# Summing the states of a first scan with adding DMAs instead of identity matmuls

## The diff under test

For rounds 0 to 6 GpSimd issues one adding DMA for each product, which adds it to u in SBUF; each waits for the one before. TensorE no longer adds these products: in round 7 it puts the summed u into the banks and adds the last two products. In every round, VectorE's product with B of the second state waits for all adds of the rounds before, and the product with C of the first state waits for the add that last read its buffer.

```diff
+        y_moved = sem("y_moved")
...
+            def product_added(g, i):
+
+                if g == i == 0:
+                    pool.wait_ge(ud_done, EC)
+                else:
+                    pool.wait_ge(y_moved, 16 * (g * GH + i))
+                pool.wait_ge(hc_done[i], g + 2)
+                nc.gpsimd.dma_start(u, hc_first[i], accum_op=ALU.add).then_inc(y_moved, 16)
+
+            for g in range(TC - 1):
+                for i in range(GH):
+                    product_added(g, i)
             key_rms(G_FIRST * 2, 0, first_columns(1, 3))
...
                 if s is FIRST_SCAN and i == 0:
                     dve.wait_ge(hc_done[i], g + 1)
+                elif s is FIRST_SCAN:
+                    if g:
+                        dve.wait_ge(y_moved, 16 * g * GH)
                 else:
                     dve.wait_ge(y_added, s * DS + g * GH + i + 1)
...
                     dst = hc_first[i]
-                    if i == 0:
-                        dve.wait_ge(y_added, g * GH + 1)
+                    if i == 0 and g:
+                        dve.wait_ge(y_moved, 16 * (g * GH - 1))
...
                 dve.wait_ge(stage_used[i], TC // 2)
+            dve.sem_inc(y_added, (TC - 1) * GH)
             gate_y(0)
...
+            def y_start():
+
+                pe.wait_ge(y_moved, 16 * (TC - 1) * GH)
+                for e in range(EC):
+                    mm(y_first[e][:], ident[:], u[:, e], True, True)
...
-            pe.wait_ge(ud_done, EC)
-            for e in range(EC):
-                mm(y_first[e][:], ident[:], u[:, e], True, True)
             for h in range(GH):
                 first_sums(1, h)
             for r in range(TC):
                 units = round_units(r)
-                if r == 0:
+                for h in range(GH):
+                    first_k(units[0], h)
+                if r == TC - 1:
+                    y_start()
                     y_sum(r, 0)
                 for h in range(GH):
-                    first_k(units[0], h)
-                if r:
-                    y_sum(r, 0)
-                first_sums(units[0], 0)
-                y_sum(r, 1)
-                first_sums(units[0], 1)
+                    first_sums(units[0], h)
+                if r == TC - 1:
+                    y_sum(r, 1)
```

## What the kernel has to compute

```python
def step(state, xs):
    d_t, B_t, C_t, u_t = xs
    dA = jnp.exp(d_t[..., None] * A)
    state = state * dA + (d_t * u_t)[..., None] * B_t[:, None, :]
    y_t = jnp.einsum('ben,bn->be', state, C_t)
    return (state, y_t)
...
_, ys = jax.lax.scan(step, state0, xs)
y = jnp.moveaxis(ys, 0, -1)
y = y + D[None, :, None] * u
y = y * jax.nn.silu(z)
```

## The kernel as it stood

| | |
|---|---|
| time, median of 3 runs | 1863.68 us (1863.4 to 1864.88) |
| span of the profiled execution | 1866.0 us |
| TensorE busy | 1779.9 us, 95% |
| VectorE busy | 1206.6 us, 65% |
| ScalarE busy | 1086.9 us, 58% |
| GpSimd busy | 258.6 us, 14% |
| DMA traffic | 176.03 MB, 94 GB/s |

### Profiler output for the unedited kernel

The page is one execution under the profiler, slowest core; times in us unless marked ns, Lnnn a source line. Parts: engine busy times, 40 slices in busy tenths (PEclk is TensorE's granted clock), DMA queues, the critical chain, the costliest instruction groups (busy, mean ns, idle before and its releaser), DMA issues.

```text
span 1866.0 us, 26239 instructions
## 1 busy us (share of the span) xinstructions
PE 1779.9 (95%) x8434; PEld 1139.2 (61%) x8434; DVE 1206.6 (65%) x1549; ACT 1086.9 (58%) x2450; POOL 258.6 (14%) x250
## 2 busy tenths in 40 slices
PE   8899999999999999999999999998899999988998
PEld 4455545767765476767645676775457767644553
DVE  6999778977785798777678977776442010114542
ACT  5767458766754785666657765664445545445450
POOL 0002011100100020000101100010031101105570
PEclk9999999999999999999999999999899999998999
DMA  7355312333221232323122233323134342401535
GB/s 228 100 170 160 111 42 68 96 86 100 79 84 63 63 97 85 84 80 106 57 86 69 80 90 83 91 79 119 46 130 85 70 87 67 85 26 68 153 122 178
DMA packets 112891, 176.03 MB, mean 94 GB/s; under 512 B 11936, under 2 KB 64416, under 8 KB 112304
## 3 DMA queue, kind: packets, MB, share of 16 engines
q1 hardware_dynamic: 97776, 157.20, 27.9%
q0 software_dynamic: 14224, 16.28, 4.2%
q10 hardware_dynamic: 816, 1.57, 0.3%
HBM read 146.29 MB, written 35.02 MB: 97 GB/s over the span
## 4 chain that ended last, share of the span: by engine, by line
PE 80%; DVE 9%; ACT 6%; issue 3%; POOL 1%; ACTq 0%; DVEq 0%; POOLq 0%
PE ps L1980 28%; PE pp L1980 18%; PE px L1980 17%; PE pd L1980 6%; PE po L1980 5%; DVE arena L1516 3%; DVE arena L1508 2%; PE pp L2336 1%; ACT hbuf L1277 1%; PE pd L2307 1%; PE po L2307 1%; DVE arena L1527 1%; DVE fsc L1680 1%; PE ps L2176 1%; POOL xg_dram L903 0%
## 5 line engine op out<-in xcount | busy, mean ns | idle before, releaser
L1516 DVE TENSOR_TENSOR_SCAN arena<-arena 128x512 f32<-128x512 f32 x256 | 292.3, 1204 | 0.7
L1277 ACT ACTIVATE hbuf<-ps,shift,rms_k 128x512 f32<-128x512 f32 x256 | 198.5, 777 | 123.3 <-PE ps L1980 115.7
L1980 PE MATMUL ps<-qkT_rows 128*128 128x512 f32 x512 | 250.7, 601 | 6.7 <-ACT hbuf L1277 2.8
L1980 PE MATMUL pp<-wq,xnT 128*128 128x256 f32 x1024 | 231.2, 379 | 2.9 <-issue 2.9
L1980 PEld LDWEIGHTS pp<-wq,xnT 128*128 128x128 f32 x1024 | 189.9, 190 | 26.9 <-ACT xnT L1232 3.6
L831 POOL TENSOR_TENSOR rms<-ssv,minus_half 128x4 f32<-128x4 f32 x64 | 79.6, 1244 | 860.3 <-ACT ssv L1253 860.3
L1016 ACT ACTIVATE arena<-arena,a_neg 128x512 f32<-128x512 f32 x256 | 163.7, 722 | 0.0
L1980 PEld LDWEIGHTS po<-v_ext,hbuf 128*128 128x128 f32 x768 | 105.9, 191 | 61.2 <-issue 61.2
L1980 PEld LDWEIGHTS ps<-qkT_rows 128*128 128x128 f32 x512 | 82.2, 190 | 83.6 <-ACT hbuf L1277 58.2
L1508 DVE TENSOR_TENSOR arena<-arena,bc 128x2048 f32<-128x2048 f32 x56 | 126.3, 2287 | 6.7 <-issue 5.6
L1735 DVE TENSOR_TENSOR xc<-xc,px 128x512 f32<-128x512 f32 x64 | 43.4, 677 | 134.2 <-PE px L1980 134.2
(11 more groups left out here) (341 smaller groups left out, 3027.0 us busy)
## 6 DMA issues: line engine op xcount, KB each, us to landing
bc<-bc_dram SPq DMA_DIRECT2D x56, 512.0 KB, 5.5
wo<-in_Wo SPq DMA_DIRECT2D x32, 512.0 KB, 3.6
wq<-in_Wq SPq DMA_DIRECT2D x32, 512.0 KB, 3.6
qkT_rows<-kt_dram SPq DMA_DIRECT2D x32, 512.0 KB, 4.5
hbuf<-in_w SPq DMA_DIRECT2D x8, 1024.0 KB, 9.4
wv<-in_Wv SPq DMA_DIRECT2D x32, 256.0 KB, 2.9
wk<-in_Wk SPq DMA_DIRECT2D x25, 256.0 KB, 3.0
kt_dram<-xnT SPq DMA_DIRECT2D x12, 512.0 KB, 3.3
```

Source lines behind the costliest of these rows:

```text
L1277: nc.scalar.activation(pT[:, h, k], ps[s_use % 2][:], ACT.Exp, bias=shift[:, 0:1], scale=rms_k[:, bass.ds(G * (GH * NT) + (h * NT + k), 1) ...
L1516: V.tensor_tensor_scan(hb[i][:, e], dA[i][:, e], hb[i][:, e], 0.0, ALU.mult, ALU.add).then_inc(scan_done[i], 1)
L1980: return nc.tensor.matmul(out, lhsT, rhs, start=first, stop=last, **kw)
```

## Measured

The kernel now needs 3.6% more time.

The changed kernel takes 1934.17 us (median of 4 runs, 1914.63 to 1942.99) against 1863.7 us before (1863.4 to 1864.88): slower by a factor of 1.0359, 95% interval 1.0304 to 1.0413. A second set of four runs gave 1927.43 us and 1.0296 (1.0233 to 1.0358). Slow executions, one of 1938.65 us here and one of 2067.03 us of the kernel before (ten executions in that set, median 1864.47 us), are left out of these ratios, and without it the second set's median is 1926.45 us. In the first set the kernel before repeated within 1.5 us; this one spread over 28.

A forecast was written before the change was run, and what follows sets the result against it. The prediction took VectorE to set the first scan's pace, with two serial adds a round overrunning their 12.0 us: 48 us of stalls less 5.5 us back, about 42 us slower, gave 1905 us, range 1862 to 1945.

The forecast's parts named there:

- The limit and the slack: First scan: VectorE sets the pace at 21.07 us a round; two serial adds have 12.0 us before VectorE stalls.
- The add on idle engines: Adding DMA of a round's product in the first scan: estimated at 5.4 to 8.8 us on idle engines.
- The add beside other traffic: First scan's rounds, engines half busy: 9.4 us per add, the pair overruns by 6.8 us, seven times 48 us.
- The 5.5 us back at the end of the scan: After the last product: TensorE's backlog gone, four matmuls left, some 3 us of VectorE's 8.47 us idle; 5.5 us return.
- The way to the other side: First scan: adds at plain-copy rate, each under 6 us, no wait, 5.5 us remain: 1858 us; chance of faster 0.24.

## Review

### Why the prediction was right or wrong

The main cause: in each of seven rounds VectorE stands still, before it may overwrite the second state's buffer, until two 1 MB adding DMAs have run one behind the other. They have about 12 us and took 15 to 22, in a second trace up to 27. In the first trace of the change these waits are 50.7 us of the 51.7 us by which the scan's gate starts later; in that second trace they are 66.2 us, with a span longer by 13.6 us. With the adds made plain copies under the same waits the kernel took 1870.1 us and the waits were 5.3 us. With as many adds, both from the first state's buffer, which is reused 18.8 us later, it took 1888.8 us. With one add a round it took 1868.0 or 1873.9 us, against 1927.4 us with two, measured again.

- **The limit and the slack: right.** The prediction took VectorE as what sets the pace, at 21.07 us a round, and 12.0 us from the first product with C to the reuse of the second state's buffer. All seven waits stand there. The 12.0 us hold for four of the seven rounds; two have 12.9 us, and the last, without ternary work in it, only 9.1.
- **The add on idle engines: right.** It was estimated at 5.4 to 8.8 us; the least disturbed took 6.9 us. The profile shows where the time goes: the add takes 5.18 us of all 16 engines, a plain copy of the same 1.05 MB 2.73 us, a factor of 1.9. The Trainium skill, Collectives: The Full Stack, section "The bandwidth ceiling: the fold count and why AG ≠ RS ≠ AR", says that an adding transfer issues two reads for one write on the same ring, and gives a measured ratio of 1.93 between the two kinds of collective; this case's ratio of an add to a copy agrees.
- **The add beside other traffic: mis-sized, and this is the larger of the two terms that made the forecast too small.** The prediction took 9.4 us for each add and 48 us of stalls, and nothing for the 0.8 us a round between the product and the first issue and between the two adds. In the first trace the mean is 9.1 us (by the chain of waits 7.6 for the first of a round, 10.5 for the second), and the stalls are 50.7 us. That this is so near is in part luck: it was the fastest of its four executions, and in the second trace the second adds average 12.6 us and the stalls are 66.2 us. The forecast was 1905 us, the medians were 1934.2 and 1927.4; the second trace's execution took 1928.4, 23.4 us more than forecast, of which 18 are stalls and 5.5 the gain forecast at the end of the scan, which did not come. What I missed is that the two adds of a round aren't alike: the second mostly coincides with the loads of B, C and weights, which SyncE's queue issues behind a store of keys. It took 9.3 us beside 0.89 MB of other traffic, 12.2 beside 2.02, and 13.2 beside 2.15. With most of the B, C and weight loads cut to one row, both adds took 7.6 us and the kernel 1898.9 us.
- **How much of the loss is the adds' own.** An estimate from the rows: with 7.2 us each and 0.9 us for issue, a pair is 15.3 us. Against 12.9 us of slack in two rounds, 12.0 in four and 9.1 in one that is about 24 us. So some 24 of the 50.7 us would stand without any neighbour, and the rest is contention; with most of the B, C and weight loads cut, 34.2 us of waits were left. The Trainium skill, DMA: Bandwidth & Descriptors, section "Issuing engines are not separate DMA queues", says that DMAs started by ScalarE, SyncE or GpSimd run on the same 16 DMA engines and interleave; the trace agrees, with the 256 KB weight loads of another issuer going from 2.9 to 4.5 us beside the adds.
- **The 5.5 us back at the end of the scan: wrong.** The step said that without its backlog TensorE would have only four matmuls left after the last product. The last two products end within 2.3 us, so eight matmuls remain whatever it did before, with small ones of the key sums between. The backlog had been 2.6 us: TensorE began to add the first of them that long after VectorE had finished it. It is gone, but the first four matmuls now take 5.6 us instead of 3.4, since the granted clock there was 0.64 (before 1.00), in part its lower level of 1.2 GHz, after TensorE had idled for 5.5 us. The matmuls of the key sums between take 1.7 us instead of 0.8. VectorE's idle time there was 8.85 us, before 8.47.
- **The way to the other side** (each add under 6 us, no wait, 1858 us) needed a plain copy's rate. Even with plain copies there was no gain: 1870.1 us. The waits for them still cost 5.3 us, and of the 5.5 us expected back at the end of the scan 1.2 came (7.3 us of idle time instead of 8.5). TensorE's 56 spared matmuls (112 recorded) were off the critical path, and none of the variants here beat the kernel before.
- **A rival that the prediction doesn't name, that the traffic itself costs,** holds in part. With both adds reading the first state's buffer, and so 18.8 us instead of 12, 24 us of loss stayed (1888.8 us). The chain of waits of that run has no add in it from 88.8 us to the gate. It runs through TensorE's key projections and their loads, which the adds made longer: 10.6 and 13.8 us for two that took 4.9 and 8.7 before, and 14.7 for one that took 7.8, with the DMA engines 86% busy. In the changed kernel the chain holds none of these loads, so there they cost nothing beside the waits for the adds.

### What to carry to other kernels

Moving work from TensorE to adding DMAs can pay only where TensorE sets the end, and in this scan VectorE did; look for the engine whose rows have no idle time first. Cost an adding DMA at about twice the engine time of a copy (1.9 times here), add up those that must run in series, and compare the sum with the time from the last write of the source buffer to its next reuse. Read from the queues' rows which other transfers fall into the same stretch, and take the duration beside them and not the average one. And when a deadline is relaxed, look for the next limit: here it was the loads that the adds had slowed.

### What the runs showed of the hardware

- An adding DMA of 1.05 MB within SBUF took 5.18 us of all 16 engines and 6.9 us to land at best; a plain copy of the same tiles took 2.73 and 4.7 us.
- The time of the changed kernel, whose path holds these DMAs, varies more: 1909.8 to 1943.0 us over eight executions, where 24 of the 25 executions of the kernel before lay between 1861.1 and 1866.9 us (the other took 2067.0). With fewer loads next to the adds the spread was 6.3 us over four.
- Loads lengthen beside adding DMAs: with both adds on the first state's buffer and the DMA engines 86% busy, a 256 KB load took 14.7 us that had taken 7.8 before the change.
- TensorE's granted clock was lower where it had gaps. In the rounds it was 0.99 before and 0.70 after, between its levels of 1.2 and 2.4 GHz, here for the same stretch of both kernels (us, busy us of each engine, clock, DMA share, GB/s). Kernel before:

```profile
68.00:210.00 142.00, 130.31 (x624) 75.29 (x624) 139.89 (x115) 96.03 (x180) 13.45 (x1) 0.99 0.50 154
```

Kernel after:

```profile
68.00:210.00 142.00, 94.02 (x422) 54.73 (x421) 106.80 (x92) 79.29 (x151) 8.59 (x10) 0.70 0.78 206
```

TensorE was busy for 130.3 us of the stretch before and for 94.0 us after, with gaps between. Inside the rounds the chain of waits holds no work of TensorE, so the low clock cost nothing there. At the end of the scan, where its sum is on the path, it cost 2.2 us: the first of the two last products took 5.6 us to add, before 3.4.
